# Two of six whole pair chunks contracted as one float32 matmul instead of three split ones

**Profile.** How to read it: one execution, slowest core, us unless ns; L and a number is a source line. 1 busy time by engine, 2 the same in 40 slices (tenths; PEclk the granted TensorE clock), 3 DMA queues, 4 the chain that set the end, 5 groups by cost and what they waited for, 6 DMA issues and landing times.

```text
span 296.6 us, 3691 instructions
## 1 busy us (share of the span) xinstructions
PE 229.1 (77%) x1306; PEld 195.8 (66%) x1306; DVE 186.1 (63%) x225; ACT 170.2 (57%) x264; POOL 140.7 (47%) x130
## 2 busy tenths in 40 slices
PE   0005927006789798999999999999899999889996
PEld 0005917004556577788987688998678898769993
DVE  0017796711887886997677798757698857842300
ACT  1023000695353679896259989257989634889313
POOL 0028877877877778787777787760000000000000
PEclk9999999999598999999999999999999999999999
DMA  6589200000011212102112201120200101110000
GB/s 148 158 265 326 77 7 7 6 8 9 6 11 22 28 17 33 14 8 28 14 21 29 29 8 20 13 29 3 32 10 0 24 5 18 20 27 0 2 0 0
DMA packets 25603, 10.98 MB, mean 37 GB/s; under 512 B 21853, under 2 KB 24509, under 8 KB 25332
## 3 DMA queue, kind: packets, MB, share of 16 engines
q1 hardware_dynamic: 21423, 8.05, 11.9%
q0 software_dynamic: 4032, 1.04, 4.0%
q10 hardware_dynamic: 130, 1.66, 1.8%
HBM read 8.18 MB, written 0.00 MB: 28 GB/s over the span
## 4 chain that ended last, share of the span: by engine, by line
PE 41%; ACT 27%; DVE 17%; issue 7%; DMA 6%; SPq 0%; DVEq 0%; ACTq 0%
PE gz_ps L479 12%; ACT gram_sb L662 9%; DMA ident_sb<-ident_dram 6%; ACT prod_hi L662 6%; PE x_ps L447 4%; DVE prod L851 4%; ACT embT L662 4%; PE x_ps L448 4%; PE x_ps L449 4%; ACT e_diag L810 3%; DVE emb L946 3%; PE sel_ps L428 3%; DVE prod_lo L832 3%; DVE gram_sb L938 2%; PE t_ps L395 1%
## 5 line engine op out<-in xcount | busy, mean ns | idle before, releaser
L351 POOL DMA_INDIRECT emb<-tbl_dram,ids_sb x126 | 140.5, 1115 | 57.9 <-issue 38.1
L832 DVE TENSOR_TENSOR prod_lo<-prod,prod_hi 128x1024 fp32r<-128x1024 f32 x48 | 58.7, 1223 | 24.7 <-ACT prod_hi L662 24.3
L662 ACT ACTIVATE prod_hi<-prod 128x1024 fp32r<-128x1024 f32 x64 | 60.5, 946 | 17.3 <-DVE prod L851 16.5
L851 DVE TENSOR_TENSOR prod<-sel_ps,base_sb 128x1024 f32<-128x1024 f32 x48 | 58.4, 1219 | 14.1 <-PE sel_ps L428 7.5
L662 ACT ACTIVATE gram_sb<-gz_ps 128x320 f32<-128x320 f32 x64 | 42.5, 771 | 2.6 <-PE gz_ps L471 2.5
L447 PE MATMUL x_ps<-prod_hi,w_hi 128*128 128x512 f32 x96 | 39.9, 415 | 5.2 <-DVE prod_lo L832 3.6
L479 PEld LDWEIGHTS gz_ps<-gram_sb,w_sb 128*128 128x128 f32 x312 | 37.1, 192 | 2.7 <-ACT gram_sb L662 1.8
L448 PE MATMUL x_ps<-prod_lo,w_hi 128*128 128x512 f32 x96 | 38.7, 403 | 0.0
L449 PE MATMUL x_ps<-prod_hi,w_lo 128*128 128x512 f32 x96 | 38.6, 402 | 0.0
L479 PE MATMUL gz_ps<-gram_sb,w_sb 128*128 128x128 f32 x312 | 37.7, 276 | 0.5 <-ACT gram_sb L662 0.5
L428 PE MATMUL sel_ps<-embT,sel_r 78*128 78x512 f32 x96 | 33.5, 433 | 2.8 <-ACT embT L662 1.8
(11 more groups left out here) (129 smaller groups left out, 356.3 us busy)
## 6 DMA issues: line engine op xcount, KB each, us to landing
w_sb<-w_dram SPq DMA_DIRECT2D x1, 2496.0 KB, 16.2
e_diag<-e_rows SPq DMA_DIRECT2D x128, 19.5 KB
emb<-tbl_dram,ids_sb POOLq DMA_INDIRECT x126, 2.4
gram_sb<-small_dram ACTq DMA_DIRECT2D x1, 1625.0 KB
wt_sb<-wt_dram SPq DMA_DIRECT2D x2, 512.0 KB, 12.7
prod<-w0a_dram SPq DMA_DIRECT2D x1, 448.0 KB
prod<-w0b_dram SPq DMA_DIRECT2D x1, 448.0 KB
prod<-sel_dram SPq DMA_DIRECT2D x1, 312.0 KB
```

Of the source, the lines that this page charges most:

```text
L351: pool.indirect_dma_start(emb[:, tile, f * D:(f + 1) * D], None, tables[f], bass.IndirectOffsetOnAxis(ap=ids_sb[:, tile * F + f:tile * F + ...
L662: return nc.scalar.activation(o, i, ACT.Copy)
L832: return nc.vector.tensor_tensor(o, whole, hi, ALU.subtract)
L851: nc.vector.tensor_tensor(prod[:, s, :, :], sel_ps[s % 2][:, :, :], base, ALU.mult).then_inc(mult_done, 1)
```

**Old kernel.**

| what | value |
|---|---|
| median of 3 runs | 299.02 us (298.44 to 299.35) |
| the profiled execution: own time / span | 298.36 us / 296.6 us |
| TensorE matmul busy | 229.1 us, 77% |
| TensorE weight load busy | 195.8 us, 66% |
| VectorE busy | 186.1 us, 63% |
| ScalarE busy | 170.2 us, 57% |
| GpSimd busy (table lookups) | 140.7 us, 47% |
| granted TensorE clock, mean | 0.983 of full speed |

**Reference program.**

```
e = stack([tbl_f[ids[:, f]] for f in range(39)], axis=1)     # 512 x 39 x 16, float32
def _L0_rec_ref(x_emb, W0, W1):
    x = x_emb
    outs = []
    for W in (W0, W1):                    # W0: 128 x (39*39), W1: 128 x (128*39)
        inter = (x[:, :, None, :] * x_emb[:, None, :, :]).reshape(B, last * F, D)
        x = jnp.einsum('bid,hi->bhd', inter, W)
        outs.append(x.sum(axis=-1))
    return jnp.concatenate(outs, axis=-1)
h = concatenate([z, dense_ctx]); h = relu(h @ W_top1 + b_top1); h = relu(h @ W_top2 + b_top2); y = h @ W_top3
```

**Modification.** Step 2 of each column (chunks 4 and 5 of the six) is no longer split. TensorE contracts each of its two chunks in one matmul of whole float32 operands, from `prod` and a new copy of the weights, `w0_whole`; ScalarE's rounding and VectorE's subtraction of that step are left out, in all 16 columns. TensorE waits there for the product instead of its low part, and the next product into the same buffer waits for the matmuls that read it. The counts of the semaphores follow. VectorE makes the weight copy once, in the preparation.

```
--- before.py
+++ after.py
@@ -42,6 +42,7 @@
 PART_ENDS = [SMALL, SMALL + 11, F]
 PARTS = len(PART_ENDS)
 LAST = STEPS - 1
+WHOLE = 2
 E = B - P
 LROWS = 96
 
@@ -118,6 +119,12 @@
     return before + uses.index(use) + 1
 
 
+def split_count(tile, n):
+
+    c, s = divmod(n, STEPS)
+    return (tile * COLS + c) * (STEPS - 1) + (s + 1 if s < WHOLE else s)
+
+
 def part(p):
 
     return (PART_ENDS[p - 1] if p else 0), PART_ENDS[p]
@@ -154,6 +161,7 @@
         prod_lo = sb("prod_lo", [P, LAST, 2, 512], F32R)
         w0_hi = sb("w0_hi", [P, CHUNKS + 1, H], F32R)
         w0_lo = sb("w0_lo", [P, CHUNKS, H], F32R)
+        w0_whole = sb("w0_whole", [P, 2, H])
         w1_sb = sb("w1_sb", [P, F, H])
         x1_sb = sb("x1_sb", [P, 2, 512])
         x1T_hi = sb("x1T_hi", [P, COLS, NG, H], F32R)
@@ -439,8 +447,14 @@
                     pe.wait_ge(w0_ready, 1)
                 if s == 0 and (tile > 0 or c > 0):
                     pe.wait_ge(x1_taken, count(tile, COLS, c))
-                pe.wait_ge(lo_done, count(tile, SLOTS, n + 1))
-                if s < LAST:
+                if s == WHOLE:
+                    pe.wait_ge(mult_done, count(tile, SLOTS, n + 1))
+                else:
+                    pe.wait_ge(lo_done, split_count(tile, n))
+                if s == WHOLE:
+                    for a in range(2):
+                        mm = nc.tensor.matmul(x1_ps[:, :], w0_whole[:, a, :], prod[:, s, a, :], start=False, stop=False)
+                elif s < LAST:
                     for a in range(2):
                         k = 2 * s + a
                         hi, lo = prod_hi[:, s, a, :], prod_lo[:, s, a, :]
@@ -700,6 +714,8 @@
 
             def products_hi(tile, n):
                 s = n % STEPS
+                if s == WHOLE:
+                    return
                 act.wait_ge(mult_done, count(tile, SLOTS, n + 1))
                 if tile > 0 or n >= STEPS:
                     act.wait_ge(main_done, count(tile, SLOTS, n - STEPS + 1))
@@ -738,7 +754,7 @@
             def take_h1(m):
                 if m == 0:
                     act.wait_ge(main_done, TILES * SLOTS)
-                    act.wait_ge(lo_done, TILES * SLOTS)
+                    act.wait_ge(lo_done, TILES * COLS * (STEPS - 1))
                 act.wait_ge(h1_ps_done, m + 1)
                 relu(h1[:, m, :], h1_ps[m], b1_sb[:, m:m + 1])
                 relu(h1_hi[:, m, :], h1_ps[m], b1_sb[:, m:m + 1]).then_inc(h1_hi_done, 1)
@@ -845,7 +861,10 @@
                 if s == 0:
                     dve.wait_ge(t_free, t_count(tile, ("base", c)))
                 if tile > 0 or n >= STEPS:
-                    dve.wait_ge(hi_done, count(tile, SLOTS, n - STEPS + 1))
+                    if s == WHOLE:
+                        dve.wait_ge(main_done, count(tile, SLOTS, n - STEPS + 1))
+                    else:
+                        dve.wait_ge(hi_done, split_count(tile, n - STEPS))
                 if s < LAST:
                     base = base_sb[:, c % 2, :].unsqueeze(1).to_broadcast([P, 2, 512])
                     nc.vector.tensor_tensor(prod[:, s, :, :], sel_ps[s % 2][:, :, :], base,
@@ -856,7 +875,9 @@
 
             def products_lo(tile, n):
                 s = n % STEPS
-                dve.wait_ge(hi_done, count(tile, SLOTS, n + 1))
+                if s == WHOLE:
+                    return
+                dve.wait_ge(hi_done, split_count(tile, n))
                 if tile > 0 or n >= STEPS:
                     dve.wait_ge(main_done, count(tile, SLOTS, n - STEPS + 1))
                 if s < LAST:
@@ -1031,6 +1052,9 @@
             dve.wait_ge(consts_in, 6 * 16)
             nc.vector.tensor_copy(sel_r[:, :], sel_sb).then_inc(sel_ready, 1)
             nc.vector.tensor_tensor(w0a_sb, w0a_sb, w0b_sb, ALU.add).then_inc(w0_sum, 1)
+            dve.wait_ge(w0_sum, 1)
+            nc.vector.tensor_copy(w0_whole[:, :, :].rearrange("p k h -> p (k h)"),
+                                  w0a_sb[:, 2 * WHOLE * H:2 * (WHOLE + 1) * H])
             dve.wait_ge(dense_hi_done, 1)
             subtract(dense3_r[32:64, :], dense3_sb[32:64, :], dense3_r[32:64, :].bitcast(F32))
             subtract(wt1d3_r[64:96, :], wt1d3_sb[64:96, :],
```

**Effect.** Slower: a run takes 0.79% more time than it did.

The changed kernel took 301.03 us, median of 6 runs (300.52 to 301.16), against 298.73 us before on the same chip (6 runs, 297.49 to 299.35). The ratio is 1.0079, interval 1.0056 to 1.0103: slower by 2.3 us, where +4.3 us had been forecast (303.3 us, from the 299.02 us known then).

A forecast was written before the change was run, and what follows sets the result against it. TensorE was taken to bound the kernel where the change acts. Full periods +3.7 us, tile 0 +0.7, last step +0.2 and lighter ScalarE -0.3 gave +4.3 us: 303.3 us, range 300.4 to 305.6.

The forecast's parts named there:

- one term of the sum: Tile 0, three steps counted: +0.7 us after what the shorter route of step 2 returns.
- The price of a whole matmul: Step 2 on TensorE: each of 32 chunks costs 0.16 to 0.20 us more, 5.1 to 6.4 us in all.
- The full periods: Three full periods, four steps each: 4.3 us, perhaps 0.2 us of each period's waits given back, +3.7 us.
- the last step: The last whole step, beside the tower's start, adds 0.2 us.
- a lighter ScalarE: ScalarE, 25.98 of 27.60 us busy and thought close to a bound, has less work: -0.3 us.
- Tile 0: 7.1 us of TensorE idle in 39.20, waits for other steps' low parts and copies that stay; three steps at +0.7 us.
- The way to the other side: ScalarE's queue sets the first parts, VectorE gives time back in tile 0: about 294.2 us; chance of faster 0.08.
- the hope for returns in the later tiles: Later tiles: perhaps 0.2 us of each period's waits given back, and -0.3 us for less ScalarE work.

**Why the prediction was right on the direction and about twice too large.**

The main cause of the measured outcome: TensorE, which sets the pace from the second tile on, pays 0.33 us for each step contracted whole, 13 times, 4.3 us in all, and the work taken off ScalarE and VectorE gives nothing back there. Against this stands tile 0, where a ring of waits through those two engines set the pace: it became 2.0 us shorter in the profiled executions, 0.8 us of it at equal clock. The kernel went from 298.7 to 301.0 us, ratio 1.0079 (1.0056 to 1.0103). With the change in tiles 1 to 3 alone it took 302.9 us against 298.5 before, with the change in tile 0 alone 296.5 us. The measured time lay inside the stated range (300.4 to 305.6 us), but 0.6 us from its lower end, and one term of the sum had the wrong sign: it is the width of the range that took in this miss, not the reasoning.

**The price of a whole matmul: right.** It was worked out from the float32 matmuls of layer 2, 0.21 us for 128 elements, times four, less three split ones of 0.23 us: 0.16 to 0.20 us a chunk. The two chunks of a step measured 1.72 instead of 1.39 us, 0.165 us a chunk.

**The full periods: right, slightly too hopeful.** From the second tile on the kernel repeats itself once a tile (a period, 48.7 us before). The prediction counted +3.7 us for twelve steps of three periods, +0.2 us for the last step, -0.3 us for a lighter ScalarE. Measured were +1.30 us a period and +1.68 us for the last five steps, 4.28 us. Nothing was given back: with the rounding and subtraction of step 2 left out and the matmuls kept, the periods stayed at 48.7 us. ScalarE's 25.98 busy us of 27.60 looked close to a bound and were not one: with 3.9 us of its work gone from each period (35.81 to 31.96 busy us), TensorE was busy as long as before, 46.8 us of 48.7.

**Tile 0: wrong in sign.** This is the step that failed. The prediction read TensorE's 7.1 us of idle time there, said that those waits were for the low parts of other steps and for copies that stay, and put three steps at +0.7 us. Measured at equal clock was -0.8 us. The waits were for other steps' low parts, true, but these came late because step 2's rounding and subtraction stood ahead of them in the queues. A ring of waits joins them: copy of the base fields, low part of the turned result, products and low parts of the next column, contraction of its first step, the next base fields. Four combinations show it, by the distance of the last two columns of tile 0 at a granted clock of 1.00:

| | split matmuls | whole matmuls |
|---|---|---|
| rounding and subtraction of step 2 made | 9.69 us | 9.72 us |
| left out | 8.99 us | 8.98 us |

The rounding and the subtraction, the split work, cost a column 0.7 us; the kind of matmul costs it next to nothing, because TensorE waits for the ring and the price goes into its waits. With the split work left out that margin is just used up: ahead of a column's first matmul the ring was done at 97.30 us and TensorE's own way, the whole matmuls in it, at 97.34 us. Only one column shows the full 0.7 us: of the 0.8 us, 0.4 came in the column before, and 0.3 were lost again behind it. The relief per column is not the 1.22 us of the subtraction or the 2.2 us of both operations. Once they are gone the same link waits for TensorE to turn the result (0.75 us ahead of its high part), and from the base copy to the turned result's low part it took 2.71 us with the split work and 1.97 us without. The way to the other side that the prediction named had one half right (VectorE gives time back in tile 0's columns, though it put 3.0 us on it) and the other half wrong (that ScalarE's queue sets the first parts of the periods).

**What the prediction did not have: the clock.** Of 34 executions of the kernel before, on two chips, 18 had a mean granted clock of 0.976 to 0.983 and a median of 298.6 us, 12 had 0.999 or more and a median of 297.8 us. The six of the changed kernel all had 0.999 or more. At equal clock the change costs 3.2 us (297.8 to 301.0), not 2.3; these are not all executions on one chip. The kernel before with only the new weight copy added, in an execution with a clock of 1.00, shows the parts: 67.04 us to the start of tile 0 against 67.40 with the change, 41.86 against 41.04 us for tile 0, +4.2 us in the later tiles, spans 295.6 and 299.3 us. The 0.4 us at the start are put down to spread: six profiles of kernels with the same preparation had 67.03 to 67.24 us there.

So of the 2.0 us between the +4.3 us forecast and the +2.3 us measured, tile 0 at equal clock accounts for 1.5 (+0.7 forecast, -0.8 measured), the clock for 0.9 (3.2 less 2.3), and the hope for returns in the later tiles, 0.7 us too much, stands against them. The remaining 0.3 us are assigned to nothing; the kernel before spreads from 297.3 to 298.1 us at a clock of 0.999 or more.

**What stays open.** In the kernel before, the clock often falls a second time in the middle of tile 0. Whether its absence is the change's doing was not shown. The low mean clock that goes with it (0.976 to 0.983) is missing in all 24 executions with step 2 of tile 0 contracted whole (with or without the split work), and there in 18 of 34 before. But with split matmuls and only the split work left out it was there in just 1 of 10, with only the weight copy added in 4 of 12, so no one part of the change is singled out. And the changed kernel's six executions had 0.999 or more, whereas the kernel with the same tile 0 and split later tiles had 0.987 to 0.988 in 10 of 14, which nothing here explains.

**What to carry to other kernels.**

Trading one engine's work for another's has to be priced stage by stage, also within one loop body: the same step was pure price where TensorE set the pace, and a gain where a ring of short waits went through the relieved engines. Idle time of the engine that is busiest says that something else sets the pace there; before calling its waits fixed, follow the operation that each wait is for one step further back, through the queue in which it stood, and ask whether the removed work is ahead of it. When two kernels differ by under one per cent, compare executions of the same granted clock before explaining the difference.

**What the runs showed of the hardware that was not expected.**

- A whole float32 matmul on 512 elements takes 0.86 us, four times 0.215 us; a float32r matmul of the same size takes 0.23 us. So splitting in three is only 20% cheaper for TensorE (0.69 against 0.86 us), while the rounding (about 1.05 us for two chunks) and the subtraction (1.22 us) come on top for the others.
- The recorded granted clock and the pace of the matmuls can differ. In the changed kernel, matmuls of 512 elements came 0.43 us apart until 83.6 us, at a recorded clock of 1.00. With the change in tile 0 alone, the recorded clock was 0.50 from 76 to 80 us, and the pace was back at 0.23 us by 82.4 us, in a second profile of the same kernel by 81.5 us. This would explain why executions of the latter at a mean clock of 0.987 to 0.988 (295.3 to 297.1 us) are no slower than those at 0.999 or more (297.1 to 297.4 us), of which no trace was taken. The timeline of the changed kernel:

```profile
82.76 0.63 PE L462 MATMUL x_ps<-prod_lo,w_hi 128*128 128x512 f32 x1
83.18 0.63 PE L463 MATMUL x_ps<-prod_hi,w_lo 128*128 128x512 f32 x1
83.61 0.49 PE L461 MATMUL x_ps<-prod_hi,w_hi 128*128 128x512 f32 x1
83.94 0.39 PE L462 MATMUL x_ps<-prod_lo,w_hi 128*128 128x512 f32 x1
```

- The granted clock can fall once more in the middle of steady work: in the kernel before at 88 us, where matmuls of 512 elements then came 0.43 us apart until 90.7 us, after 4 us in which TensorE was busy for 2.96 us and waited twice, 0.44 and 0.76 us. Waits of that length do not always bring it down. In that same execution 0.54 us ahead of 97.95 and 0.80 us ahead of 99.22 us did not. With the change in tiles 1 to 3 alone, where tile 0 is split as before, 0.42 and 0.75 us ahead of 88.30 us did not, and 0.53 and 0.79 us ahead of 98.00 us did.
